# One program text for both halves of an expert's weights, weight pieces loaded singly, two context groups brought forward

### What is the reference?

```python
si = einsum('bnd,d->bn', ctx, Wm[0, :256]);  sj = einsum('bnd,d->bn', ctx, Wm[0, 256:])
mix = 0.6 * sigmoid(si[:, :, None] + sj[:, None, :] + bm[0]) + 0.4 * layernorm(x)
x = x + tanh(g_xattn[0]) * mix
y = layernorm(x).reshape(4096, 1024)
probs = softmax(y @ wg)                      # wg: 1024 x 8
idx = argmax(probs);  gate = probs[idx]
out = gate * (y @ W[idx].T + b[idx])         # one expert for each token
x = x + tanh(g_ffn[0]) * out.reshape(x.shape)
```

### What was edited?

VectorE's and ScalarE's text of a slot now holds one branch with four weight pieces, for the half n of 16 (two to an expert) that the table names; the weights in SBUF are kept in four halves. So that at most one half falls to a slot, each expert is given two slots at least, and the table grows from 42 to 48 slots (the loops skip empty ones). Weight pieces are loaded singly (four DMAs of 128 KB in place of four of 256 KB for two pieces). SyncE's loop turn has two slots, not six. Semaphores of the rows are two, not three, and GpSimd waits for the store of two slots earlier ahead of a scatter. In the first stage the loads of context groups 2 and 3 stand ahead of the tiles 4 to 7, their sums ahead of the first tile, and four small loads go from SyncE's queue to ScalarE's. What is left out below is the renaming that follows from this (halves instead of experts, registers as buffer numbers).

```diff
-    SLOTS = -(-((N + E * (P - 1)) // P + 1) // TURN) * TURN
+    SLOTS = -(-(2 * (E - 1) + N // P) // TURN) * TURN
     TAB = SLOTS + TURN
+    HALVES = 2 * E
...
-        wt = sb("wt", [P, 2, 2, K, H], F32R)
+        sj_flat = sj[:, 0, :, :].rearrange("p n c -> p (n c)")
+        end_by_slot = sj_flat[:, 0:TAB * E].rearrange("p (s e) -> p s e", e=E)
+        n_begun, newest, nth, base, not_last, used, kinds = [
+            sj_flat[:, TAB * (E + j):TAB * (E + j + 1)] for j in range(7)]
+        wt = sb("wt", [P, 4, 2, K, HALF], F32R)
...
-        w_landed = [sem(f"w_landed{s}") for s in range(WR // 2)]
+        w_landed = [sem(f"w_landed{s}") for s in range(WR)]
         xb_landed = [sem(f"xb_landed{s}") for s in range(2)]
-        rows_landed = [sem(f"rows_landed{s}") for s in range(RING)]
-        out_stored = [sem(f"out_stored{s}") for s in range(RING)]
+        rows_landed = [sem(f"rows_landed{s}") for s in range(2)]
+        out_stored = [sem(f"out_stored{s}") for s in range(2)]
...
-            with nc.allow_non_contiguous_dma(reason="512 weights, once, as columns"):
-                sp.dma_start(wcol[:, :], mix_w.rearrange("a (c p) -> p (a c)", p=P)).then_inc(wcol_landed, 16)
-            sp.dma_start(gates[:, 0:1], g_xattn.unsqueeze(0).to_broadcast([P, 1])).then_inc(gates_landed, 16)
-            sp.dma_start(gates[:, 1:2], g_ffn.unsqueeze(0).to_broadcast([P, 1])).then_inc(gates_landed, 16)
-            sp.dma_start(gates[:, 2:3], mix_b.unsqueeze(0).to_broadcast([P, 1])).then_inc(gates_landed, 16)
             for t in range(4):
-                sp.dma_start(xr[:, t, 0:H], tile_of(x_t, t)).then_inc(x_landed[t], 16)
-            sp.dma_start(wg_sb[:, :, :], wg.rearrange("(k p) e -> p k e", p=P)).then_inc(wg_landed, 16)
-            for t in range(4, 8):
...
             for g in (2, 3):
                 load_context(g)
-            for t in range(8, 12):
+            sp.dma_start(wg_sb[:, :, :], wg.rearrange("(k p) e -> p k e", p=P)).then_inc(wg_landed, 16)
+            for t in range(4, 12):
...
-            def load_pieces(e, m):
+            def load_piece(e, m):
                 for q in (0, 2, 1, 3):
-                    sp.dma_start(w_raw[32 * q:32 * (q + 1), m % WR:m % WR + 2, :, :].rearrange("i a b c -> i (a b) c"),
-                                 W[bass.ds(e, 1), P * m:P * (m + 2), QW * q:QW * (q + 1)]
-                                 .rearrange("a (b i) c -> i (a b) c", i=32)).then_inc(w_landed[m % WR // 2], 16)
+                    sp.dma_start(w_raw[32 * q:32 * (q + 1), m % WR, :, :],
+                                 in_blocks(W[e, P * m:P * (m + 1), :], q)).then_inc(w_landed[m % WR], 16)
+            def load_piece_of(n, m):
+                w_rows = W.rearrange("e o h -> (e o) h")
+                for q in (0, 2, 1, 3):
+                    sp.dma_start(w_raw[32 * q:32 * (q + 1), m, :, :],
+                                 in_blocks(w_rows[bass.ds(HALF * n + P * m, P), :], q)).then_inc(w_landed[m], 16)
...
-            with sp.Fori(0, SLOTS // TURN) as i:
-                for r in range(TURN):
-                    t = TURN * i + r
-                    work = sp.value_load(slot_tab[0:1, 0, bass.ds(t, 1)], min_val=0, max_val=4)
+            for m in range(WR):
+                sp.wait_ge(w_turned, K - WR + m + 1)
+                load_piece(1, m)
+            with sp.Fori(0, SLOTS // 2) as i:
+                for r in range(2):
+                    t = 2 * i + r
+                    work = sp.value_load(slot_tab[0:1, 0, bass.ds(t, 1)], min_val=0, max_val=3)
                     with sp.If(work > 0):
                         sp.wait_ge(xb_turned, t + 2)
-                        load_blocks(sp, row_of(t + 3), r + 3)
-                        with sp.If(work > 2):
-                            before = sp.value_load(slot_tab[0:1, 3, bass.ds(t, 1)], min_val=0, max_val=E - 2)
-                            with sp.If(before < E - 2):
-                                e = sp.value_load(slot_tab[0:1, 3, bass.ds(t, 1)], min_val=0, max_val=E - 3)
-                                for m in range(0, WR, 2):
-                                    sp.wait_ge(w_turned, K * e + K + WR + m + 2)
-                                    load_pieces(e + 2, m)
+                        load_blocks(sp, sp.value_load(slot_tab[0:1, 2, bass.ds(t + 3, 1)], min_val=0,
+                                                      max_val=E * N - P), r + 3)
+                        with sp.If(work > 1):
+                            n = sp.value_load(slot_tab[0:1, 3, bass.ds(t, 1)], min_val=2, max_val=HALVES - 1)
+                            with sp.If(n < HALVES - 1):
+                                n = sp.value_load(slot_tab[0:1, 3, bass.ds(t, 1)], min_val=2, max_val=HALVES - 2)
+                                for m in range(WR):
+                                    sp.wait_ge(w_turned, WR * n + m + 1)
+                                    load_piece_of(n + 1, m)
                             with sp.Else():
                                 sp.nop()
-                            sp.nop()
-                        with sp.Else():
-                            sp.nop()
-                        odd = sp.snap(work % 2)
-                        with sp.If(work > 1):
-                            with sp.If(odd < 1):
+                            with sp.If(work < 3):
                                 e = sp.value_load(slot_tab[0:1, 1, bass.ds(t, 1)], min_val=0, max_val=E - 2)
-                                for m in range(WR, K, 2):
-                                    sp.wait_ge(w_turned, K * e + K + m - WR + 2)
-                                    load_pieces(e + 1, m)
                                 sp.wait_ge(w_ready, K * e + K + 1)
...
             def slot(t, r, i):
-                slot_scalars(t + 1, 2 * i + (r + 1) // RING, (r + 1) % RING)
+                slot_scalars(t + 1, RING * i + (r + 1) // 2, (r + 1) % RING, (r + 1) % 2)
+                if r > 1:
+                    settled(out_stored[r % 2], 16 * RING * i + 16 * (r // 2))
+                else:
+                    with pool.If(i > 0):
+                        settled(out_stored[r % 2], 16 * RING * i)
+                    with pool.Else():
+                        pool.nop()
                 settled(finished, t + 3)
...
+            with nc.allow_non_contiguous_dma(reason="512 weights, once, as columns"):
+                act.dma_start(wcol[:, :], mix_w.rearrange("a (c p) -> p (a c)", p=P)).then_inc(wcol_landed, 16)
+            act.dma_start(gates[:, 0:1], g_xattn.unsqueeze(0).to_broadcast([P, 1])).then_inc(gates_landed, 16)
+            act.dma_start(gates[:, 1:2], g_ffn.unsqueeze(0).to_broadcast([P, 1])).then_inc(gates_landed, 16)
+            act.dma_start(gates[:, 2:3], mix_b.unsqueeze(0).to_broadcast([P, 1])).then_inc(gates_landed, 16)
...
             context_copy(3)
+            score_columns(2)
+            score_columns(3)
             half_tanh(2)
...
-                    def pieces(e, first):
-                        par = act.snap(e % 2)
-                        for m in range(first, first + K // 2):
-                            cut_high(e, m, par, (cut_b, cut_a)[m % 2])
-                    def first_pieces(t=t):
-                        e = act.value_load(slot_tab[0:1, 1, bass.ds(t, 1)], min_val=0, max_val=E - 1)
-                        pieces(e + 1, 0)
-                    def last_pieces(t=t):
-                        e = act.value_load(slot_tab[0:1, 3, bass.ds(t, 1)], min_val=0, max_val=E - 2)
-                        pieces(e + 1, K // 2)
+                    def table_of(j, u, top):
+                        return act.value_load(slot_tab[0:1, j, bass.ds(u, 1)], min_val=0, max_val=top)
+                    work = table_of(0, t, 3)
                     with act.If(work > 0):
+                        behind = (r + 2) % RING
                         settled(summed, t + 1)
-                        xt_high(t + 2, (r + 2) % RING, cut_a)
-                        with act.If(work > 2):
-                            last_pieces()
+                        xt_high(t + 2, behind, cut_a)
+                        with act.If(work > 1):
+                            n = table_of(3, t, HALVES - 1)
+                            place = act.snap(n % 4)
+                            for m in range(WR):
+                                cut_high(n, m, place, (cut_b, cut_a)[m % 2])
                         with act.Else():
                             act.nop()
-                        odd = act.snap(work % 2)
-                        with act.If(work > 1):
-                            with act.If(odd < 1):
-                                first_pieces()
-                            with act.Else():
-                                act.nop()
-                            act.nop()
-                        with act.Else():
-                            act.nop()
-                        exp_sum(t + 1, (r + 1) % RING)
```

(180 more changed lines are left out.)

77 lines of the change are left out of this document (31 added, 46 removed).

### What does the profiler show before the change?

One profiled execution on the slowest core, in us unless ns is written; L12 is line 12 of the kernel. 1 busy time (PEld: TensorE's weight loads), 2 busy tenths in 40 slices (PEclk: granted clock), 3 DMA queues, 4 the chain that ended last, 5 costly groups with the idle time before them and its releaser, 6 DMA issues.

```text
span 650.5 us, 13699 instructions
## 1 busy us (share of the span) xinstructions
PE 570.7 (88%) x2877; PEld 454.5 (70%) x2878; DVE 402.5 (62%) x526; ACT 280.7 (43%) x408; POOL 329.8 (51%) x497
## 2 busy tenths in 40 slices
PE   8699989777759989988979999975999799999980
PEld 6688767665328868867768877854888588788860
DVE  3747675755789947926953884756388358844330
ACT  4498867874324423413432442423244134423210
POOL 1657886888302345336336335424644364456640
PEclk9699877998789989989989999996999999999995
DMA  7863777684889996975995698669659557555630
GB/s 258 325 228 132 201 280 270 229 255 174 267 261 227 272 219 185 266 180 177 255 254 178 177 266 234 186 195 239 197 136 268 162 190 177 185 178 183 196 104 9
DMA packets 82475, 136.24 MB, mean 209 GB/s; under 512 B 10000, under 2 KB 62736, under 8 KB 82320
## 3 DMA queue, kind: packets, MB, share of 16 engines
q1 hardware_dynamic: 67344, 81.88, 49.6%
q0 software_dynamic: 9792, 33.82, 13.5%
q10 hardware_dynamic: 5184, 19.17, 9.0%
HBM read 101.01 MB, written 35.93 MB: 211 GB/s over the span
## 4 chain that ended last, share of the span: by engine, by line
PE 21%; issue 21%; DVE 17%; DMA 12%; POOL 11%; ACT 5%; ACTq 4%; SPq 3%; DVEq 3%; POOLq 1%
PE pair L1143 10%; DVE wt L849 7%; DMA rows<-table 6%; PE pair L1068 5%; DVE pair L844 4%; PE pair L1056 3%; DMA table<-xr,pos 3%; POOL table L480 2%; DVE xt L861 2%; ACT wt L661 2%; POOL scal L517 2%; DMA w_raw<-in_L_ffn_W 2%; DMA ctx_in<-in_ctx 1%; PE pair L1046 1%; POOL ln_b L466 1%
## 5 line engine op out<-in xcount | busy, mean ns | idle before, releaser
L1143 PE MATMUL pair<-wt,xt 128*128 x1728 | 408.4, 399 | 35.7 <-DVE rows L871 28.8
L1143 PEld LDWEIGHTS pair<-wt,xt 128*128 128x128 f32 x1728 | 331.0, 192 | 113.2 <-issue 40.4
L524 POOL TENSOR_TENSOR rows<-rows,rb 128x1024 f32<-128x1024 f32 x37 | 88.9, 2403 | 64.7 <-ACT rb L680 63.2
L661 ACT ACTIVATE wt<-pair 128x1024 f32 (+1 forms) x64 | 65.6, 1027 | 78.5 <-DVE pair L844 76.8
L857 DVE STREAM_TRANSPOSE pair<-xb 128x1024 f32<-128x1024 f32 x38 | 47.8, 1257 | 65.1 <-issue 60.9
L667 ACT ACTIVATE xt<-pair 128x1024 fp32r<-128x1024 f32 x38 | 39.0, 1026 | 110.4 <-DVE pair L857 94.3
L861 DVE TENSOR_TENSOR xt<-pair,xt 128x1024 fp32r<-128x1024 f32 x38 | 46.5, 1224 | 61.6 <-ACT xt L667 61.6
L844 DVE STREAM_TRANSPOSE pair<-w_raw 128x1024 f32<-128x1024 f32 x64 | 79.8, 1250 | 3.6 <-ACT xc_tr L616 1.7
L849 DVE TENSOR_TENSOR wt<-pair,wt 128x1024 f32 (+1 forms) x64 | 77.3, 1207 | 6.0 <-ACT wt L661 6.0
L680 ACT ACTIVATE rb<-bias_bc,scal 128x1024 f32 (+1 forms) x37 | 46.0, 1244 | 66.4 <-POOL scal L521 66.4
L517 POOL TENSOR_TENSOR scal<-scal,minus_one 128x1 f32<-128x1 f32 x37 | 20.4, 551 | 102.2 <-ACT ez L672 102.2
(11 more groups left out here) (127 smaller groups left out, 379.9 us busy)
## 6 DMA issues: line engine op xcount, KB each, us to landing
w_raw<-in_L_ffn_W SPq DMA_DIRECT2D x128, 256.0 KB
xb<-table SPq DMA_DIRECT2D x156, 128.0 KB
rows<-table ACTq DMA_DIRECT2D x36, 520.0 KB
xr<-in_x SPq DMA_DIRECT2D x32, 512.0 KB, 5.8
ctx_in<-in_ctx SPq DMA_DIRECT2D x8, 512.0 KB, 6.5
bias_bc<-in_L_ffn_b SPq DMA_DIRECT2D x8, 512.0 KB
sj<-sj_row SPq DMA_DIRECT2D x3, 512.0 KB, 5.1
rows<-table SPq DMA_DIRECT2D x2, 520.0 KB
```

Of the source, the lines that this page charges most:

```text
L524: nc.gpsimd.tensor_tensor(rows[:, k, 0:H], rows[:, k, 0:H], rb[:, :], ALU.add).then_inc(base_ready, 1)
L661: nc.scalar.activation(wt[:, bass.ds(par, 1), 0, :, P * m:P * (m + 1)].rearrange("p a k o -> p (a k) o"), ps[:, :].rearrange("p (k o) -> p ...
L1143: last = nc.tensor.matmul(out_ps[r % 2][:, HALF * h:HALF * (h + 1)], xt[:, r % RING, x_part, k, :], wt[:, bass.ds(par, 1), w_part, k, HALF ...
```

### What were the times without the change?

| what | value |
|---|---|
| median of three runs | 655.07 us (648.9 to 657.78) |
| the profiled execution: time / span | 652.22 us / 650.5 us |
| TensorE busy (88% of the span) | 570.7 us |
| VectorE busy (62%) | 402.5 us |
| ScalarE busy (43%) | 280.7 us |
| GpSimd busy (51%) | 329.8 us |
| the matmuls of the slots (1728) | 408.4 us |
| mean granted TensorE clock | 0.93 of full speed |

### Did it help?

The kernel now needs 5.9% less time.

The changed kernel takes 614.37 us (median of 10 runs, 610.62 to 619.68); the kernel before took 652.18 us in the same set of runs (median of 10, 648.9 to 657.78). The ratio is 0.9412, 95% interval 0.9372 to 0.9452: 38 us, or 5.9%, faster. Some executions fall into a slower state; ratios are of the fast ones alone, so they differ a little from the ratio of the medians. The forecast of 641 us (625 to 657) had the direction, and about a third of the size.

A forecast was written before the change was run, and what follows sets the result against it. TensorE was taken as the limit in the slots, with 408.4 us of matmuls and 35.7 us idle ahead of them. From 655 us, minus 13 (shorter jumps), minus 2 (first stage), plus 1 (charges) gave 641 us, range 625 to 657.

The forecast's parts named there:

- the unexplained waits of VectorE (60.9 us in 18 waits): VectorE, always ahead of the transposition of the next slot's rows: waits up to 10.5 us each, read as instruction fetch.
- the term of 13 us: Slots: one text replacing three groups of pieces shortens jumps, removing about half of TensorE's 28.8 us wait for VectorE's output.
- The first stage, counted at 2 us: Start: context loads ahead of x tiles 4 to 7 take about 3.7 us of issue off the path; 2 us counted.
- The charge of 1 us: Whole kernel: twice as many weight DMAs, a longer table and one more GpSimd wait cost 1 us.
- The strongest way to the other side: Slots: loop jump and queues set fetch waits, SyncE delays weights; idle grows 14 us, near 669 us; slower by over 2%: 0.10.

### Why was the prediction wrong in its size?

The forecast was 641 us, between 625 and 657; the kernel took 614.37 us.

**The main cause of the gain is that VectorE's loop no longer has to be fetched again on every turn.** A branch that is never taken was added to each slot of the changed kernel's VectorE loop, and nothing else, so that VectorE's program had 993 instructions (1000 before, 591 after). The time went from 614.4 to 661.7 us. The slots took 437.3 us, as in the kernel before (437.4), in place of 413.2; VectorE's unexplained waits were 44.3 us in place of 2.4, and TensorE's waits for VectorE's output 28.5 us in place of 9.0 (28.8 before). Of the 39.7 us between the traces before and after, 24.2 lie in the slots, 10.2 in the first stage and 5.3 at the end.

The chain of waits alone would not show this. Its share by engine before, after, and in the changed kernel with only the first stage put back as it was:

```profile
PE 21%; issue 21%; DVE 17%; DMA 12%; POOL 11%; ACT 5%; ACTq 4%; SPq 3%; DVEq 3%; POOLq 1%
```

```profile
PE 39%; DVE 16%; issue 12%; DMA 11%; POOL 8%; ACT 5%; ACTq 3%; DVEq 2%; POOLq 1%; SPq 0%
```

```profile
PE 18%; issue 18%; DVE 17%; DMA 16%; POOL 13%; ACT 5%; ACTq 5%; DVEq 3%; SPq 2%; POOLq 1%
```

From the first to the second "issue" gives way to TensorE, but the third is close to the first, although its slots took 414.4 us and VectorE's unexplained waits were 1.7 us: the share of "issue" in the chain does not tell whether the loop is fetched again.

- *That the unexplained waits of VectorE (60.9 us in 18 waits) are instruction fetch*: right. The queue that brings program text moved 143 packets before, 16 after, and 75 with the branch that made VectorE's program long again.
- *That shorter jumps bring half of TensorE's 28.8 us, some 13 us, because the loop keeps six slots and its jump back stays*: this is the step that failed, the term of 13 us; the mechanism was right and its size was not. The jump back stayed, but its target no longer has to be fetched, so nearly all waits went at once: VectorE's unexplained waits fell to 2.4 us, TensorE's waits for its output to 9.0 us, and the slots took 24.2 us less. Whether the loop is fetched again comes as a step, not smoothly with the length of a jump: with a never-taken branch of one instruction in each slot (615 instructions in VectorE's program in place of 591) the packets went from 16 to 51 and the time up by 13 us, and with twelve (681) they stayed at 52. Only beyond that does the price grow with the length: 993 instructions brought 75 packets and another 28 us.
- *What was left out of the slots*: the clock. Before, its grant was 0.54 of full speed in the 4.6 us behind a gap of 10.5 us; without such gaps its mean over the slots is 0.99 in place of 0.97, and the matmuls take 403.5 us in place of 408.4. These 4.9 us and 19.3 us of idle time make the 24.2 us where 13 were forecast.
- *The end was left out altogether*: 18.4 us became 13.1. The last output of VectorE is not the end of the kernel: the loops still run through the empty slots, and the kernel with VectorE's long text took 37.3 us for the same 12 empty slots. That it is the fetches that make this slow fits the packets (12 before, none after, 15 with the long text) and was not tested apart.
- *The first stage, counted at 2 us*: too small. Put alone into the kernel before, the new order brought 6.9 us (ratio 0.9894, 0.9854 to 0.9934). The prediction took 3.73 us for the issue of x tiles 4 to 7, but that row is the first of the four alone; together they took 5.22 us, and the loads of context groups 2 and 3 behind them were issued at 12.51 us, after the change at 7.11 us (start, duration, what; before, then after):

```profile
7.25 5.22 SPq L299 DMA_DIRECT2D xr<-in_x  x4
12.51 0.95 SPq L303 DMA_DIRECT2D ctx_in<-in_ctx  x2
```

```profile
7.11 1.45 SPq L295 DMA_DIRECT2D ctx_in<-in_ctx  x2
16.38 3.65 PE L1008 MATMUL pair<-ident,ctx_in 128*128 128x128 f32 x16
```

TensorE's transposition of context group 2 began at 16.38 us in place of 21.36 us, and its 6.0 us of waiting for that load were gone. The prediction wrote about half of its 3.73 us off to other limits. Those took back part of the 5.0 us at first: the first matmul of the routing began at 30.10 us in place of 31.99 us (at 28.2 to 28.6 us in the other five traces with the new order). The rest of the gain came in the tiles behind, and why is not shown.
- *The charge of 1 us for twice as many weight DMAs, the longer table and one more wait on GpSimd*: no sign of it. VectorE's idle time ahead of the weight transpositions was 3.6 us before and 2.9 us after, and the end with its 12 empty slots got shorter.
- *The strongest way to the other side, that SyncE with double the issues brings weights later*: it did not occur; TensorE's idle time fell from 35.7 to 15.7 us. SyncE's own text matters little: with its loop of six slots put back the kernel took 620.5 us, ratio 0.9487 against 0.9412, with intervals that overlap.

Two things stay open: how much of the 6 to 7 us of the first stage is the context's order and how much the four small loads on ScalarE's queue, and by what rule text stays on the chip; a loop that was moved without a change of its length was not tried.

### What carries over to other kernels?

When an engine's waits end with "issue" (no reason that the profile shows), and the long ones stand at the same place of a loop, look at the packets of the instruction queue, stage by stage, before looking at data. If they go on through a loop, shorten the text of the engine that waits, dead branches included, until the packets stop; stopping just short of that leaves much of the stall, and a few added instructions can bring it back (24 in VectorE's program cost 13 us here). The gain on a full engine can be larger than its gaps: here the matmuls, too, got 4.9 us shorter, since with shorter gaps the clock fell less.

### What did the runs show of the hardware?

- Text that is never executed can cost time: 64 instructions in a branch that no slot takes, in each of the six slots of VectorE's loop, made the kernel 45 us slower, and a single one in each (24 instructions in the program with the tests and jumps) 13 us.
- A fetch can hold VectorE for 10 us (10.37 and 10.48 us before, 10.01 and 10.03 us with the branch of 64), though the packets are 8 KB and fill 0.3% to 0.6% of the DMA engines' time.
- The Trainium skill, "Runtime: NRT & Kernel Launch", section "Instruction fetch mechanics", says that most engines hold 32 KiB of text, 512 instructions, in two blocks, and that a taken branch to a place outside them waits for a DMA. The traces agree that a loop can be fetched again on its turns and that the engine waits for it (75 packets and 44.3 us of unexplained waits with the branch of 64, 16 packets and 2.4 us without). Read as the length of a loop that stays, 512 does not fit: VectorE's program has 591 instructions after the change and 615 with the branch of one, and in both traces VectorE runs 260 ahead of the slots, so the loop has at most 331 and 355; the first stays, the second is fetched again. It would fit if what counts is how many blocks the loop touches, which no run here shows.
